# Two rearrangements in layer 0 of a two-layer decoder kernel: the residual addition on GpSimd moved behind a batch's last selection, two weights quantised in pieces over four batches

## The chip, the cores and the metric

The kernel runs on one Trainium2 chip, as one program on 8 cores. Each core has TensorE (matrix products), VectorE, ScalarE, GpSimd and SyncE, which issues the DMAs; the rows call them PE, DVE, ACT, POOL and SP. The metric is the device time in microseconds of the slowest core.

## The reference

The input `x` has 8 batches of 512 tokens of 256 features; a context `ctx_1024` has the same shape. Two decoder layers of three parts each are applied, every part as `x = x + part(layernorm(x))`:

```python
x = x + _L0_attn_ref(_layernorm(x, axis=-1), L0_attn_Wqkv, L0_attn_conv_w, ...)
x = x + _L0_xattn_ref(_layernorm(x, axis=-1), ctx_1024, L0_xattn_Wq, ...)
x = x + _L0_ffn_ref(_layernorm(x, axis=-1), L0_ffn_clip_x, L0_ffn_clip_down, ...)
x = x + _L1_attn_ref(_layernorm(x, axis=-1), L1_attn_Wq, L1_attn_Wk, ...)
x = x + _L1_xattn_ref(_layernorm(x, axis=-1), ctx_1024, ctx_1024, L1_xattn_Wq, ...)
x = x + _L1_ffn_ref(_layernorm(x, axis=-1), L1_ffn_w_gate, L1_ffn_w_up, L1_ffn_w_down)
```

What matters here is layer 0. `_L0_attn_ref` is causal attention with 16 heads of 16 over keys and values compressed four to one by a grouped convolution, followed by an output projection and the real part of a Fourier transform over features and tokens. `_L0_xattn_ref` lets each query attend to one key only (there are as many keys as queries), so it comes to a projection of the context plus a bias. `_L0_ffn_ref` fake-quantises its activations by one maximum over all batches, and its three weights by row:

```python
def _weight_fake_quant(w):
    scale = jnp.max(jnp.abs(w), axis=1, keepdims=True) / QMAX
    return jnp.clip(_ste_round(w / scale), -QMAX - 1.0, QMAX) * scale
```

## The kernel before, in words

Because of that one maximum, every core computes layer 0's attention and cross attention for all 8 batches (`layer0_mixing`, L211), and the batch of its own last. Then come the quantised feed-forward (`quantised_ffn`), layer 1's two attentions for the core's own batch (`own_batch`) and the last feed-forward (`fp4_ffn`).

`layer0_mixing` is written by hand: one program for each engine, each a loop over the batches `b`, with semaphores between them. An engine works strictly in the order of its program. TensorE (L790 to L856) does for batch b the scores, in four rounds n (`scores`, L674), and the products with the values (`values`, L697); between them lie the projections of batch b + 1 (`keys_values`, `queries`), cross attention of b (`cross`), the Fourier transform of b - 1 (`project_z`, `transform`), and, late in the turn, the row rounds of b + 1 (`row_round`, L638). These compute scores in another layout, from which VectorE takes each row's maximum (`maxima`, L888): four calls, then `minus_maxima`. The maxima are turned by TensorE and copied by ScalarE (`copy_ntop`, L514, the copy is L517) at the start of the next turn, and every exponential needs them. ScalarE takes the exponentials of a round in two halves (L527).

GpSimd's program is L453 to L482. For each round, `mask(b, n)` (L437) zeroes the keys in the future by two `affine_select` (L443), the selections; `values(b, n)` waits for both. Between the masks GpSimd takes the roots of the variances (`root`, helper at L1656 and L1658) and, once in a turn, `add_bias(b - 1)` (L428): two additions of 128x1024 elements, one of the residual stream as loaded (L433), one of the biases (L435). `add_transform(b - 1)`, one turn later on VectorE, waits for both.

SP's program is L389 to L411. In turn b it issues `load_x(b + 4)`, `load_residual(b + 2)`, which waits for the first of `add_bias(b)`'s additions, since the buffer is then free, `load_ctx(b + 2)`, and in turn 1 `load_weight(2)`, which waits for the second weight to be through quantisation, for there is one buffer `raw` for the raw weights.

VectorE's program is L1062 to L1127. In turn b: `turn_n(b - 1, 3)`, `divide`, `turn_o` and `fold` of b - 1, `add_transform(b - 2)`, `keys_values(b + 1)`, `moments(b + 3)` as long as there is such a batch, `turn_n(b, 0)`, `next_moments(b - 2)`, `turn_n(b, 1)`, `divide(b, 0)`, `turn_o(b, 0)`, `shifts(b + 3)`, `turn_n(b, 2)`, the first `maxima(b + 1)`, `next_peak(b - 2)` (L995, seven short operations from L1003 to L1014, GpSimd's root among their inputs), the other maxima and `minus_maxima`. `turn_n(b, n)` (L921) empties the PSUM bank PV, for which `values(b, n + 1)` waits. Behind the loop follow the folds, transforms and peaks of the last batches (L1118 to L1127).

`quantise_weight(n)` (L1017 to L1036) takes a weight of `raw`: the maximum of each row (L1024), its reciprocal and two small scalings (L1026 to L1029), the scaling of the rows (L1032, six instructions of 256 columns for the first two weights, two of 704 for the third), a clip (L1034) and a subtraction (L1036). It is called in turn 0 for the first weight (gate), in turn 1 ahead of `turn_n(1, 2)` for the second (up), and at the end of turn 2 for the third (down). TensorE needs the quantised weights (`turn_weight`, L744) in turns 6 and 7 and behind the loop.

Of the kernel before, what the change touches and what calls it, by code (L numbers as in the profile page):

```python
# [14 lines left out]
ALU = mybir.AluOpType  # L15
ACT = mybir.ActivationFunctionType
AX = mybir.AxisListType
# [31 lines left out]
QMAX = 127.0  # L49
# [15 lines left out]
ROUND = 1.5 * 2 ** 23  # L65
# [17 lines left out]
PT_RING = 3  # L83

XIN_RING = 3

# [122 lines left out]
def layer0_mixing(nc, ins, g):  # L211
# [9 lines left out]
    with Stage(nc) as ctx:  # L221
# [134 lines left out]
        def _(sp):  # L356
# [47 lines left out]
            for b in range(B):  # L404
                if b + XIN_RING + 1 < B:
                    load_x(b + XIN_RING + 1)
                if b + 2 < B:
                    load_residual(b + 2)
                    load_ctx(b + 2)
                if b == 1:  # L410
                    load_weight(2)  # L411

        @block.gpsimd
        def _(pool):
# [52 lines left out]
            for b in range(B):  # L467
                if b + 1 < B:
                    end_keys(b + 1)
                mask(b, 0)  # L470
                mask(b, 1)
                if b + 3 < B:
                    root(b + 3, 0, aggr, eps_done, rstd_done)
                if b:
                    add_bias(b - 1)
                mask(b, 2)
                if b >= 2:
                    root(b - 2, 1, aggr2, eps2_done, rstd2_done)
                mask(b, 3)
            add_bias(B - 1)  # L480
            for b in (B - 2, B - 1):
                root(b, 1, aggr2, eps2_done, rstd2_done)  # L482
# [376 lines left out]
        def _(dve):  # L859
# [61 lines left out]
            def turn_n(b, n):  # L921

                dve.wait_ge(pv_done.sem, pv_done.at(b, n + 1))
                dve.transpose(nt[:, n, :, :].rearrange("p a c -> p (a c)"), PV[:, :]).then_inc(nd_turned.sem, 1)  # L924
# [89 lines left out]
                dve.tensor_copy(mr[:, :, 1::2], rstd[:, 1, :].unsqueeze(2).broadcast_to([P, TT, copies])).then_inc(kept.sem, 1)  # L1014
                dve.wait_ge(kept.sem, kept.at(b, 1))

            def quantise_weight(n):  # L1017

                rows = raw[:, 0:FT * D if n < 2 else KT * F].rearrange("p (t n) -> p t n", t=FT if n < 2 else KT)
                nt = rows.shape[1]  # L1020
                dve.wait_ge(raw_in.sem, 16 * min(2 * n + 2, 5))
                dve.wait_ge(raw_padded.sem, 1)
                base = weight_steps(n)
                dve.tensor_reduce(w_scale[:, n, 0:nt], rows, AX.X, ALU.max, apply_absolute_value=True).then_inc(w_step.sem, 1)  # L1024
                dve.wait_ge(w_step.sem, base + 1)
                dve.reciprocal(w_inv[:, n, 0:nt], w_scale[:, n, 0:nt]).then_inc(w_step.sem, 1)  # L1026
                dve.wait_ge(w_step.sem, base + 2)
                dve.tensor_scalar(w_inv[:, n, 0:nt], w_inv[:, n, 0:nt], QMAX, None, ALU.mult).then_inc(w_step.sem, 1)
                dve.tensor_scalar(w_scale[:, n, 0:nt], w_scale[:, n, 0:nt], 1.0 / QMAX, None, ALU.mult).then_inc(w_step.sem, 1)  # L1029
                dve.wait_ge(w_step.sem, base + 4)  # L1030
                for t in range(nt):
                    dve.tensor_scalar(rows[:, t, :], rows[:, t, :], w_inv[:, n, t:t + 1], ROUND, ALU.mult, ALU.add).then_inc(w_step.sem, 1)  # L1032
                dve.wait_ge(w_step.sem, base + 4 + nt)
                dve.tensor_scalar(rows, rows, ROUND + QMAX, ROUND - QMAX - 1, ALU.min, ALU.max).then_inc(w_step.sem, 1)  # L1034
                dve.wait_ge(w_step.sem, base + 5 + nt)
                dve.tensor_scalar(q_weights[n][:, :].rearrange("p (t n) -> p t n", t=nt), rows, ROUND, None, ALU.subtract).then_inc(w_step.sem, 1)  # L1036

            def last_rows():

# [38 lines left out]
            for b in range(B):  # L1078
                more = b + 1 < B
                if b:  # L1080
                    turn_n(b - 1, 3)
                weigh_last(b)
                if b:
                    divide(b - 1, 1)
                    turn_o(b - 1, 1)
                    fold(b - 1)
                else:
                    quantise_weight(0)
                if b >= 2:
                    add_transform(b - 2)  # L1090
                if more:
                    keys_values(b + 1)
                if b + 3 < B:
                    moments(b + 3, 0, bn, aggr)
                turn_n(b, 0)
                if b >= 2:
                    next_moments(b - 2)
                turn_n(b, 1)
                divide(b, 0)
                turn_o(b, 0)  # L1100
                if b + 3 < B:
                    shifts(b + 3)
                if b == 1:
                    quantise_weight(1)
                turn_n(b, 2)
                if more:
                    maxima(b + 1, 0, (0, 1, 2))
                if b >= 2:
                    next_peak(b - 2)
                if more:  # L1110
                    maxima(b + 1, 0, (3,))
                if more:
                    maxima(b + 1, 1, (0, 1, 2))
                    maxima(b + 1, 1, (3,))
                    minus_maxima(b + 1)
                if b == 2:
                    quantise_weight(2)
            turn_n(B - 1, 3)  # L1118
            divide(B - 1, 1)
            turn_o(B - 1, 1)  # L1120
# [1547 lines left out]
```

## Time and profile before

| | us |
|---|---|
| median of 3 runs | 691.33 |
| lowest and highest run | 690.88, 691.43 |
| profiled execution, its own time | 690.66 |
| its span, slowest core (core 3) | 688.9 |
| spans of the 8 cores | 685.3 to 688.9 |

The times of the runs are whole executions; the span of the profiled execution goes from the first to the last instruction of its slowest core, and all rows below are from that core, with times from the start of its span. Over the span TensorE is busy for 76%, VectorE for 70%, ScalarE and GpSimd for 35% each, DMA moves 38 GB/s in the mean. `layer0_mixing`'s loop takes the stretch from about 75 to 375 us. As the engines there wait for each other in a ring, the shares say little; what a late instruction costs is read from the timeline of the engines, batch by batch.

### The profile page before, as it was taken

Reading aid. Unit: us, or ns where it says so; the run is one execution under the profiler, and the core shown is the slowest. Engines: PE = TensorE matmul, PEld = TensorE weight load, DVE = VectorE, ACT = ScalarE, POOL = GpSimd, SP = SyncE. Lnnn points to the kernel's source line nnn. Section 1 sums busy time; section 2 is a strip of 40 time slices with the busy share of each in tenths; the row PEclk is TensorE's granted clock in tenths of the full one; section 3 lists DMA queues with packets and bytes.
Section 4 is the critical chain, followed back from the end, with each engine's and each line's share of the span. In section 5 each row is a group of like instructions: output and inputs, shape, how many; then the busy total and the mean of one; then the engine's idle time right before and its main releaser. Section 6 shows DMA issues by size and latency. Waiting matters only on the chain. (4 is left out here: it accounts for less than half of the span.)

```text
span 688.9 us, 9420 instructions; the slowest of 8 cores (685.3 to 688.9 us)
## 1 busy us (share of the span) xinstructions
PE 526.6 (76%) x3488; PEld 287.5 (42%) x3488; DVE 481.0 (70%) x964; ACT 241.6 (35%) x386; POOL 237.8 (35%) x230
## 2 busy tenths in 40 slices
PE   3597989898879989999876257886487896373895
PEld 3343445452634536464524222342232433242463
DVE  1512857679696876969698858887759587645582
ACT  0112343525234342625333048885210651020121
POOL 0200231707127180716174157784110232211341
PEclk9877899999989989999969559998589998678799
DMA  7531020202002010101000068100000000000000
GB/s 202 144 112 32 0 74 1 93 1 98 37 1 92 1 61 2 61 2 61 2 0 1 0 117 263 38 1 0 1 0 1 1 2 1 0 0 1 0 0 31
DMA packets 15459, 26.52 MB, mean 38 GB/s; under 512 B 3845, under 2 KB 9390, under 8 KB 15286
## 3 DMA queue, kind: packets, MB, share of 16 engines
q1 hardware_dynamic: 15414, 25.92, 12.7%
q8 instruction: 28, 0.46, 0.3%
q14 instruction: 17, 0.14, 0.1%
HBM read 24.85 MB, written 1.33 MB: 38 GB/s over the span
## 5 line engine op out<-in xcount | busy, mean ns | idle before, releaser
L443 POOL TENSOR_SCALAR_AFFINE_SELECT pt<-pt 128x1024 f32<-128x1024 f32 x64 | 71.0, 1131 | 164.4 <-ACT pt L527 164.2
L527 ACT ACTIVATE pt<-psum 128x1024 f32<-128x1024 f32 x64 | 62.1, 1023 | 56.4 <-PE psum L684 56.4
L894 DVE TENSOR_REDUCE top<-psum 128x8 f32<-128x264 f32 (+1 forms) x64 | 50.3, 827 | 45.1 <-PE psum L657 44.9
L620 PE MATMUL psum<-wckv,xt 128*128 128x512 f32 x128 | 69.0, 678 | 0.8 <-ACT xt L499 0.8
L620 PEld LDWEIGHTS psum<-wckv,xt 128*128 128x128 f32 x128 | 38.1, 314 | 21.4 <-issue 12.4
L706 PE MATMUL psum<-pt,v 128*32 128x512 f32 x256 | 37.1, 652 | 12.7 <-POOL pt L443 9.7
L1358 POOL TENSOR_TENSOR h<-up,gate 128x512 f32<-128x512 f32 x32 | 40.7, 1290 | 11.9 <-ACT up L1514 11.4
L682 PE MATMUL psum<-qt,kpad 32*128 32x512 f32 x256 | 39.0, 681 | 2.3 <-ACT pt L527 2.3
L652 PE MATMUL psum<-kpad,qt 32*128 32x258 f32 (+3 forms) x512 | 30.3, 351 | 8.9 <-DVE top L894 2.9
L1508 ACT ACTIVATE gate<-psum,sw 128x512 f32<-128x512 f32 (+1 forms) x48 | 33.0, 696 | 10.2 <-PE psum L1476 5.1
L924 DVE STREAM_TRANSPOSE nt<-psum 128x512 f32<-128x512 f32 x32 | 22.6, 706 | 17.1 <-PE psum L706 16.9
L740 PE MATMUL psum<-wvo,ctx_t 128*128 128x256 f32 x128 | 34.2, 413 | 0.0
L1476 PE MATMUL psum<-xqt,q_wg 128*128 128x512 bf16 (+1 forms) x96 | 31.9, 417 | 2.6 <-ACT xqt L1492 1.8
L1408 DVE TENSOR_REDUCE hmax<-h 128x1 f32<-128x512 f32 (+1 forms) x48 | 30.2, 675 | 4.2 <-POOL h L1358 4.1
L1476 PE MATMUL psum<-xqt,q_weight 128*128 128x512 bf16 (+1 forms) x96 | 31.1, 408 | 0.0
L1822 POOL TENSOR_SCALAR_AFFINE_SELECT d_pt<-d_pt 128x512 f32<-128x512 f32 x16 | 11.9, 767 | 53.8 <-ACT d_pt L1866 53.8
L628 PE MATMUL psum<-xt,wq 128*128 128x512 f32 x64 | 29.5, 603 | 0.0
L740 PEld LDWEIGHTS psum<-wvo,ctx_t 128*128 128x128 f32 x128 | 24.7, 203 | 11.0 <-issue 7.5
L652 PEld LDWEIGHTS psum<-kpad,qt 32*128 32x128 f32 x512 | 18.2, 194 | 22.7 <-DVE top L894 13.0
L1866 ACT ACTIVATE d_pt<-psum 128x1024 f32<-128x1024 f32 (+1 forms) x24 | 19.8, 881 | 11.0 <-PE psum L1983 11.0
L2122 DVE TENSOR_REDUCE d_top<-psum 128x4 f32<-128x1536 f32 (+3 forms) x12 | 22.5, 1928 | 0.9 <-PE psum L1951 0.9
L1514 ACT ACTIVATE up<-psum,sw 128x512 f32<-128x512 f32 x32 | 22.5, 702 | 0.4 <-PE psum L1476 0.3
(340 smaller groups left out, 1101.6 us busy)
## 6 DMA issues: line engine op xcount, KB each, us to landing
xin<-in_x SPq DMA_DIRECT2D x8, 512.0 KB, 6.0
ctx_t<-in_ctx_t SPq DMA_DIRECT2D x8, 512.0 KB, 4.6
xres<-in_x_mirrored SPq DMA_DIRECT2D x8, 512.0 KB, 3.7
rot<-in_rot SPq DMA_DIRECT2D x1, 1024.0 KB, 11.1
raw_weight<-in_l0f_down SPq DMA_DIRECT2D x1, 704.0 KB, 6.3
f_raw<-in_l1f_down SPq DMA_DIRECT2D x1, 704.0 KB, 9.8
raw_weight<-in_l0f_gate SPq DMA_DIRECT2D x1, 640.0 KB, 5.4
raw_weight<-in_l0f_up SPq DMA_DIRECT2D x1, 640.0 KB, 4.8
```

Of the source, the lines that this page charges most:

```text
L443: pool.affine_select(out=p, in_=p, pattern=[[0, 2], [1, S]], compare_op=ALU.is_ge, fill=0.0, base=1, channel_multiplier=-CF).then_inc(mask ...
L527: act.activation(pt[:, n % 2, 2 * i:2 * i + 2, :], quad[:, 2 * i:2 * i + 2, :], ACT.Exp, scale=D ** -0.5)\
L620: last = pe.matmul(KV[:, :], xt[:, k, i:i + CF * (NC - 1) + 1:CF], wckv[:, i, k, :], start=i == 0 and k == 0, stop=i == CF - 1 and k == KT ...
L652: pe.matmul(scores_of(r, t), qt[group(r), b % 2, f, P * t:P * (t + 1)], kpad[group(r), b % 2, f, :, 0:nk], start=t == tiles[0], stop=False ...
L682: pe.matmul(quad[:, r, :], kpad[group(r), b % 2, f, e, 0:NC], qt[group(r), b % 2, f, :], start=True, stop=False)
L706: last = pe.matmul(PV[group(r), :], v[:, b % 2, 8 * f + 2 * r + e, :], pt[:, n % 2, r, :], start=True, stop=True)
L740: last = pe.matmul(TA[:, D * (t % 2):D * (t % 2 + 1)], ctx_t[:, b % 2, k, P * t:P * (t + 1)], wvo[:, k, :], start=k == 0, stop=k == KT - 1)
L894: last = dve.tensor_reduce(top[:, t, :, 2 * f:2 * f + 2], quad[:, :, OFF[t]:OFF[t] + 2 * nk].rearrange("p r (e k) -> p r e k", e=2), AX.X, ...
L1358: pool.tensor_tensor(h[:, i, :], up[:, n, :], gate[:, i % GATES, :], ALU.mult).then_inc(pool_h.sem, 1)
L1408: dve.tensor_reduce(hmax[0:FR[i], FT * b + i:FT * b + i + 1], h[0:FR[i], i, :], AX.X, ALU.max, apply_absolute_value=True).then_inc(hmax_do ...
L1476: done = pe.matmul(pb[j + 2 * (i % PRODUCTS)][0:n, :], w[:, k, P * i:P * i + n], xqt[:, b % 2, k, :], start=k == 0, stop=k == KT - 1)
L1508: act.activation(gate[0:n, i % GATES, :], pb[2 + 2 * (i % PRODUCTS)][0:n, :], ACT.Silu, scale=sw[0:n, 0, i:i + 1])\
```

## The change

GpSimd's `add_bias(b - 1)` moves from between `mask(b, 1)` and `mask(b, 2)` to behind `mask(b, 3)`. `quantise_weight` gets three parts: 0 is the maximum to the small scalings, 1 the scaling of the rows, 2 the clip and the subtraction. The first weight still has all three in turn 0. Of the other two, `WEIGHT_PARTS` gives the parts (n, part) to turns: (1, 0) and (1, 1) to turn 1, (1, 2) to turn 2, (2, 0) to turn 3, (2, 1) to turn 4, (2, 2) to turn 5, each behind `turn_n(b, 2)` and ahead of the first `maxima(b + 1)`. SP's `load_weight(2)` moves from turn 1 to turn 2.

```diff
--- before.py
+++ after.py
@@ -83,6 +83,8 @@
 PT_RING = 3
 
 XIN_RING = 3
+
+WEIGHT_PARTS = ((), ((1, 0), (1, 1)), ((1, 2),), ((2, 0),), ((2, 1),), ((2, 2),), (), ())
 
 
 
@@ -407,7 +409,7 @@
                 if b + 2 < B:
                     load_residual(b + 2)
                     load_ctx(b + 2)
-                if b == 1:
+                if b == 2:
                     load_weight(2)
 
         @block.gpsimd
@@ -471,12 +473,12 @@
                 mask(b, 1)
                 if b + 3 < B:
                     root(b + 3, 0, aggr, eps_done, rstd_done)
-                if b:
-                    add_bias(b - 1)
                 mask(b, 2)
                 if b >= 2:
                     root(b - 2, 1, aggr2, eps2_done, rstd2_done)
                 mask(b, 3)
+                if b:
+                    add_bias(b - 1)
             add_bias(B - 1)
             for b in (B - 2, B - 1):
                 root(b, 1, aggr2, eps2_done, rstd2_done)
@@ -1014,26 +1016,30 @@
                 dve.tensor_copy(mr[:, :, 1::2], rstd[:, 1, :].unsqueeze(2).broadcast_to([P, TT, copies])).then_inc(kept.sem, 1)
                 dve.wait_ge(kept.sem, kept.at(b, 1))
 
-            def quantise_weight(n):
+            def quantise_weight(n, part):
 
                 rows = raw[:, 0:FT * D if n < 2 else KT * F].rearrange("p (t n) -> p t n", t=FT if n < 2 else KT)
                 nt = rows.shape[1]
-                dve.wait_ge(raw_in.sem, 16 * min(2 * n + 2, 5))
-                dve.wait_ge(raw_padded.sem, 1)
                 base = weight_steps(n)
-                dve.tensor_reduce(w_scale[:, n, 0:nt], rows, AX.X, ALU.max, apply_absolute_value=True).then_inc(w_step.sem, 1)
-                dve.wait_ge(w_step.sem, base + 1)
-                dve.reciprocal(w_inv[:, n, 0:nt], w_scale[:, n, 0:nt]).then_inc(w_step.sem, 1)
-                dve.wait_ge(w_step.sem, base + 2)
-                dve.tensor_scalar(w_inv[:, n, 0:nt], w_inv[:, n, 0:nt], QMAX, None, ALU.mult).then_inc(w_step.sem, 1)
-                dve.tensor_scalar(w_scale[:, n, 0:nt], w_scale[:, n, 0:nt], 1.0 / QMAX, None, ALU.mult).then_inc(w_step.sem, 1)
-                dve.wait_ge(w_step.sem, base + 4)
-                for t in range(nt):
-                    dve.tensor_scalar(rows[:, t, :], rows[:, t, :], w_inv[:, n, t:t + 1], ROUND, ALU.mult, ALU.add).then_inc(w_step.sem, 1)
-                dve.wait_ge(w_step.sem, base + 4 + nt)
-                dve.tensor_scalar(rows, rows, ROUND + QMAX, ROUND - QMAX - 1, ALU.min, ALU.max).then_inc(w_step.sem, 1)
-                dve.wait_ge(w_step.sem, base + 5 + nt)
-                dve.tensor_scalar(q_weights[n][:, :].rearrange("p (t n) -> p t n", t=nt), rows, ROUND, None, ALU.subtract).then_inc(w_step.sem, 1)
+                if part == 0:
+                    dve.wait_ge(raw_in.sem, 16 * min(2 * n + 2, 5))
+                    dve.wait_ge(raw_padded.sem, 1)
+                    dve.tensor_reduce(w_scale[:, n, 0:nt], rows, AX.X, ALU.max, apply_absolute_value=True).then_inc(w_step.sem, 1)
+                    dve.wait_ge(w_step.sem, base + 1)
+                    dve.reciprocal(w_inv[:, n, 0:nt], w_scale[:, n, 0:nt]).then_inc(w_step.sem, 1)
+                    dve.wait_ge(w_step.sem, base + 2)
+                    dve.tensor_scalar(w_inv[:, n, 0:nt], w_inv[:, n, 0:nt], QMAX, None, ALU.mult).then_inc(w_step.sem, 1)
+                    dve.tensor_scalar(w_scale[:, n, 0:nt], w_scale[:, n, 0:nt], 1.0 / QMAX, None, ALU.mult).then_inc(w_step.sem, 1)
+                elif part == 1:
+                    dve.wait_ge(w_step.sem, base + 4)
+                    for t in range(nt):
+                        dve.tensor_scalar(rows[:, t, :], rows[:, t, :], w_inv[:, n, t:t + 1], ROUND, ALU.mult, ALU.add).then_inc(w_step.sem, 1)
+                else:
+                    dve.wait_ge(w_step.sem, base + 4 + nt)
+                    dve.tensor_scalar(rows, rows, ROUND + QMAX, ROUND - QMAX - 1, ALU.min, ALU.max).then_inc(w_step.sem, 1)
+                    dve.wait_ge(w_step.sem, base + 5 + nt)
+                    dve.tensor_scalar(q_weights[n][:, :].rearrange("p (t n) -> p t n", t=nt), rows, ROUND, None, ALU.subtract)\
+                       .then_inc(w_step.sem, 1)
 
             def last_rows():
 
@@ -1085,7 +1091,8 @@
                     turn_o(b - 1, 1)
                     fold(b - 1)
                 else:
-                    quantise_weight(0)
+                    for part in range(3):
+                        quantise_weight(0, part)
                 if b >= 2:
                     add_transform(b - 2)
                 if more:
@@ -1100,9 +1107,9 @@
                 turn_o(b, 0)
                 if b + 3 < B:
                     shifts(b + 3)
-                if b == 1:
-                    quantise_weight(1)
                 turn_n(b, 2)
+                for n, part in WEIGHT_PARTS[b]:
+                    quantise_weight(n, part)
                 if more:
                     maxima(b + 1, 0, (0, 1, 2))
                 if b >= 2:
@@ -1113,8 +1120,6 @@
                     maxima(b + 1, 1, (0, 1, 2))
                     maxima(b + 1, 1, (3,))
                     minus_maxima(b + 1)
-                if b == 2:
-                    quantise_weight(2)
             turn_n(B - 1, 3)
             divide(B - 1, 1)
             turn_o(B - 1, 1)
```

## Rows read from the trace of the kernel before

**Rows 1.** Timeline of ScalarE: the copies of the turned maxima (L517), batches 1 to 6. Columns: start us, us, engine, line.

```profile
109.71 0.60 ACT L517 ACTIVATE ntop_t<-psum 128x512 bf16<-128x512 bf16 x1
147.87 0.60 ACT L517 ACTIVATE ntop_t<-psum 128x512 bf16<-128x512 bf16 x1
187.66 0.60 ACT L517 ACTIVATE ntop_t<-psum 128x512 bf16<-128x512 bf16 x1
231.52 0.60 ACT L517 ACTIVATE ntop_t<-psum 128x512 bf16<-128x512 bf16 x1
272.31 0.60 ACT L517 ACTIVATE ntop_t<-psum 128x512 bf16<-128x512 bf16 x1
307.18 0.60 ACT L517 ACTIVATE ntop_t<-psum 128x512 bf16<-128x512 bf16 x1
```

**Rows 2.** Timeline of TensorE, batches 1, 4 and 5; in brackets idle before, and releaser.

```profile
130.85 1.07 PE L706 MATMUL psum<-pt,v 128*32 128x512 f32 x8 [1.62 <-POOL pt L443]
...
254.28 1.94 PE L706 MATMUL psum<-pt,v 128*32 128x512 f32 x8 [3.24 <-POOL pt L443]
...
298.46 0.72 PE L652 MATMUL psum<-kpad,qt 32*128 32x258 f32 x8
```

**Rows 3.** Windows, batches 4 and 5: stretch, us, each engine's busy time, granted clock, DMA.

```profile
254.00:260.00 6.00, 5.72 (x26) 3.80 (x27) 0.96 (x3) 0.02 (x1) 3.63 (x6) 0.51 0.00 0
...
288.00:294.00 6.00, 6.00 (x47) 3.26 (x40) 5.48 (x7) 4.19 (x5) 5.92 (x6) 1.00 0.43 175
```

**Rows 4.** Timeline of VectorE, late in batch 5.

```profile
292.90 0.72 DVE L924 STREAM_TRANSPOSE nt<-psum 128x512 f32<-128x512 f32 x1
296.50 1.91 DVE L894 TENSOR_REDUCE top<-psum 128x8 f32<-128x264 f32 x3 [2.88 <-PE psum L657]
298.33 0.23 DVE L1003 TENSOR_TENSOR ext<-ext,mv 128x4 f32<-128x4 f32 x2
...
299.52 1.23 DVE L894 TENSOR_REDUCE top<-psum 128x8 f32<-128x1032 f32 x1
```

**Rows 5.** Timeline of GpSimd, batch 5: first addition and last mask.

```profile
284.84 2.35 POOL L433 TENSOR_TENSOR x<-x,xres 128x1024 f32<-128x1024 f32 x1
...
293.36 2.05 POOL L443 TENSOR_SCALAR_AFFINE_SELECT pt<-pt 128x1024 f32<-128x1024 f32 x2
```

**Rows 6.** Timeline of VectorE, end of batch 7 and the fold behind it.

```profile
363.14 1.01 DVE L1003 TENSOR_TENSOR ext<-ext,mv 128x4 f32<-128x4 f32 x2
...
367.31 0.72 DVE L924 STREAM_TRANSPOSE nt<-psum 128x512 f32<-128x512 f32 x1 [1.50 <-PE psum L706]
...
371.45 2.57 DVE L956 TENSOR_TENSOR ee<-even 128x258 f32<-128x258 f32 x1
```

**Rows 7.** Timeline of GpSimd over the same stretch.

```profile
363.01 2.05 POOL L443 TENSOR_SCALAR_AFFINE_SELECT pt<-pt 128x1024 f32<-128x1024 f32 x2
371.31 2.43 POOL L433 TENSOR_TENSOR own_x<-own_x,xres 128x1024 f32<-128x1024 f32 x1 [6.25 <-ACT own_x L540]
```

**Rows 8.** Timeline of VectorE: quantising, first weight (one row) and second.

```profile
79.32 3.25 DVE L1032 TENSOR_SCALAR raw_weight<-raw_weight,w_inv 128x256 f32<-128x256 f32 x6
...
130.73 1.74 DVE L1024 TENSOR_REDUCE w_scale<-raw_weight 128x6 f32<-128x1536 f32 x1
...
133.06 1.67 DVE L1032 TENSOR_SCALAR raw_weight<-raw_weight,w_inv 128x256 f32<-128x256 f32 x6
134.77 0.96 DVE L1034 TENSOR_SCALAR raw_weight<-raw_weight 128x1536 f32<-128x1536 f32 x1
```

**Rows 9.** Timeline of VectorE, batch 2: `turn_n(2, 1)`.

```profile
166.18 0.71 DVE L924 STREAM_TRANSPOSE nt<-psum 128x512 f32<-128x512 f32 x1
```

**Rows 10.** Timeline of SP, turn 1: issues of a residual and the third weight.

```profile
165.73 0.33 SPq L367 DMA_DIRECT2D xres<-in_x_mirrored  x1
...
166.87 0.43 SPq L381 DMA_DIRECT2D raw_weight<-in_l0f_down  x1
```

**Rows 11.** DMA issues, the third weight: KB, us from issue to landing.

```profile
raw_weight<-in_l0f_down SPq DMA_DIRECT2D x1, 704.0 KB, 6.3
```

## The prediction

> **What bounds the kernel now.** The change lies in `layer0_mixing`, so I read that stage, first by batches. Each batch copies its turned maxima once on ScalarE (L517); I call the start of that copy T. From batch 5 to 6 T advances by 34.87 us; from 1 to 2 by 38.16, then 39.79, 43.86 and 40.79 [rows 1]. Against 34.87, batches 1 to 4 lose 3.3, 4.9, 9.0 and 5.9 us, 23.1 in all. That is what any change here can win.
>
> Next, TensorE's timeline. In batches 1 and 3 it waits 1.6 us for GpSimd's selection before the third `values` (L706), in 2 and 4 3.2 us; one of each stands in [rows 2], of two each. `mask(b, 2)` comes late because `root` and the 4.7 us of `add_bias` are ahead of it on GpSimd. After the longer wait the granted clock is 0.51, the level of 1.2 GHz, for 6 us; in batch 5 it is 1.00, 2.4 GHz [rows 3]. Batch 4 loses 5.9 us of which 3.2 are the wait, so that clock costs 2.7; in batch 2 the same sum leaves 1.7. The 1.6 us wait leaves the matmul behind it at 1.07 us against 1.94 behind the longer one [rows 2]: at 2.4 GHz. The rest, 1.7 us in batch 1 and 7.4 in batch 3, I put down to a weight quantised in one piece on VectorE in each of them.
>
> Last, the slack of VectorE late in a batch. In batch 5 `turn_n(b, 2)` ends at T + 21.3, the first `maxima` starts at T + 24.2 and ends at T + 26.1, and `next_peak` runs until the next `maxima` at T + 27.2 [rows 4]. TensorE's next row round (L652) starts at T + 26.15, 0.05 us behind the first maxima [rows 2]. So VectorE has 2.9 us of slack before the first maxima and none behind it: what comes later there is TensorE's delay one for one.
>
> **The move of add_bias.** Removed: its two additions, 2.35 us each [rows 5], ahead of `mask(b, 2)`. In batches 5 and 6, without `root(b + 3)`, the mask was already early enough; now it is everywhere. The waits of 1.6 to 3.2 us and their clock are gone: 1.6 in batch 1, 4.9 in 2, 1.6 in 3, 5.9 in 4. Added: the two additions follow `mask(b, 3)`, which ends at T + 23.1 in batch 5 [rows 5] and a little sooner with GpSimd free. They run from about T + 22.9 to 25.3 and 25.3 to 27.7. `add_transform(b)` wants them one batch later, at T + 7 of that batch: nothing waits. The next mask is due after T + 5 of the next batch: covered.
>
> But GpSimd and VectorE exclude each other. `fold`'s L956, 258 columns, took 2.57 us, where 1536 columns (L1034) take 0.96 [rows 8]: a GpSimd addition had started 0.14 us before it, and it ended 0.28 us after that addition. `next_peak`'s L1003, 128x4, took 1.01 us in batch 7, where GpSimd was selecting, and 0.23 in batch 5 without [rows 4, 6, 7]. The six scalings (L1032) of the first weight took 3.25 us, those of the second 1.67 [rows 8]; two selections lay over the first. Reductions and transposes keep their lengths under the same selections, and I take them as free. The Trainium skill, "SBUF — State Buffer", "SBUF: two separate sides", says that a VectorE operation with two SBUF inputs or in a two-port mode and a GpSimd operation shut each other out for the whole instruction. The rows agree as far as they go; by the page GpSimd's `root` blocks as well, which no row here shows: an estimate by the page is 0.2 us more in batches 2 and 4, 0.4 on the sum, and I leave it out.
>
> So `next_peak`, due at T + 26.0, now meets the second addition and starts at T + 27.7: 1.6 us, which TensorE then stands idle, in each of batches 2 to 6, also in 5 and 6 that lose nothing now.
>
> **The pieces.** Durations: maximum 1.74, six scalings 1.67 in all, clip 0.96, and the subtraction the same [rows 8]; the third weight has 1408 columns for 1536 and is taken a tenth shorter. Each scaling excludes GpSimd [rows 8]; clip and subtraction, of the same kind, are taken alike. Where two or more follow each other, an addition gets in between, since the two engines take turns.
>
> - Batch 1, pieces (1, 0) and (1, 1): the maximum runs T + 21.3 to 23.05, the reciprocal to 23.3, the next one waits for the first addition (25.3), the first scaling for the second (27.7), and the six end at 29.1. The maxima start 4.9 us late (alone, some 4.0 us of work in 2.9 of slack, it would be 1.1). TensorE stands 4.9 us and the clock falls as behind the 3.2: 2.4, between 1.7 and 2.7. Loss 7.3.
> - Batch 2, (1, 2): turn_n(b, 1) stands at T + 18.3 there [rows 9], for VectorE also takes the moments of batch 5; turn_n(b, 2) then ends near T + 22.7. Clip behind the selection to 23.7, addition to 25.9, subtraction to 26.75: maxima 2.5 late; next_peak 0.4 more. An idle time of 2.5 lies between 1.6 (clock kept) and 3.2 (lost): half of 2.4 on top. Loss 4.0.
> - Batch 3, (2, 0): its data. `load_weight(2)` is now in SP's turn 2, behind `load_residual(4)`, which waits for the first addition of add_bias(2). That was in mid batch; it is now T3 + 25.3. The weight's transfer is issued 1.14 us after the residual's [rows 10] and lands 6.3 us later [rows 11]: T3 + 32.7. VectorE waits for it in front of the maxima from T3 + 22.7, although nothing needs this weight before batch 7. With 2.1 us for the piece, the maxima start at T3 + 34.8, 10.6 late. TensorE stands 10.6 us; clock 2.4. Loss 13.0. Behind these on SP are only load_x(7) and later residuals, wanted at T4 + 12 and after: covered.
> - Batch 4, (2, 1): two scalings with an addition between: 2.0 late, 0.4 at next_peak, half the clock's price. Loss 3.6.
> - Batch 5, (2, 2): clip and subtraction fit into the 2.9 us around the selection, but push the additions back by 1.2, so next_peak is held until T + 28.9: loss 2.5.
> - Batch 6: next_peak alone, 1.6.
> - Batch 7 and the tail: add_bias(6) now runs from mask(7, 3) (363.0) [rows 7] on. VectorE is there with next_peak(5) (363.1) and then turn_n(7, 3) (367.3) [rows 6], the head of the chain that ends the stage. Two additions hold next_peak to about 369.6: 2.3 late; the fold behind it meets add_bias(7) as today, with 0.6 less of a wait. Loss 1.7.
>
> **The sum.** Losses after: 7.3 + 4.0 + 13.0 + 3.6 + 2.5 + 1.6 + 1.7 = 33.7, against 23.1 now: 10.6 us slower. The profiled execution took 690.66 us (span 688.9), 0.67 under the median of 691.33; so 701.3 by it, 701.9 by the median. I say 701.6. Nothing outside this stage changes; the later stages start later as a whole.
>
> Bounds: the clock's price per long stall is 0 to 2.7, so batches 2 and 4 each run from -1.2 to +1.5, batch 1 and 3 each to -2.4 or +0.3; the landing may differ by a fifth, 1.3 either way; in each stall the order in which the two engines take the ports moves one addition, 2.4. Together some -7 to +7.
>
> **Rivals.**
> 1. *The ports cost little; faster.* Place: the 22.9 to 27.7 stretch. If VectorE's short operations slip in between GpSimd's, batch 1 loses 1.1, 2 0.3, 4 to 6 and the tail nothing, and batch 3 keeps 13.0 for its data: 14.4 against 23.1, 8.7 faster, 682.6. It decides if the blocked time at each addition is under 0.7 us on average. For: most small operations in the trace run at 0.16. Against: both examples above are blocked to the end. Chance 0.12.
> 2. *The third weight is there in time.* If batch 3 paid only for its piece and next_peak (2.3 for 13.0), the time would be 691: no change. Against it stands the order of SP's program, which nothing can overtake. 0.05.
> 3. *Every stall halves the clock and the additions get in once more* (at the moves after L1028 or within next_peak, 2.4 each in two batches): about 5 more, 707. 0.18.
> 4. *A partial lock*, half the price in each batch: 695. 0.1.
> The forecast: 0.55.
>
> **How the numbers follow.** A measurement of this kernel can tell about 0.2%, 1.4 us, from no change. Faster: rival 1, 0.12. Same: rival 2, 0.05. Slower: the rest, 0.83. The range 693 to 709 takes in the forecast with its bounds and rivals 3 and 4, and leaves out rival 1 and 2.
>
> **What would show it.** T steps of about 42, 39, 48, 38.5, 37.4 and 36.5 for batches 1 to 6; no TensorE wait for GpSimd at L706; 10 us of idle VectorE before L1024 in batch 3, released by a DMA, issued on SP behind the residual of batch 4; L1003 of some 1.7 us or more in each batch from 2 on; L1032 of over 2 us in batch 1; TensorE idle before L652 with VectorE's `top` as releaser and PEclk near 0.5 behind it in batches 1 and 3. The forecast is wrong if L1003 stays at 0.2 under an addition, or if the steps of batches 5 and 6 remain at 34.9.

## The result, and the profile after

The changed kernel takes 707.45 us (median of 3 runs, 707.30 to 708.06) against 691.33: 16.1 us slower, a ratio of 1.024 with a 95% interval of 1.0224 to 1.0255. The profiled execution took 708.06 us (its own time before: 690.66). Its slowest core is core 5 with a span of 706.3 us, and all rows of after are from that core unless another is named. In some runs of several kernels one die shows a lower granted clock and the time is longer; the times and ratios of the experiments are of the other runs (674.2 us, in the last expectation, is the median with them of a kernel whose other runs have 672.9). Up to the quantising, line numbers are 2 higher than before: the copy of the turned maxima is L519, the row round L654, `maxima` L896, the additions L435 and L437.

First the starts of the copy, timeline of ScalarE, batches 1 to 7; they answer to [rows 1].

```profile
109.10 0.60 ACT L519 ACTIVATE ntop_t<-psum 128x512 bf16<-128x512 bf16 x1
151.54 0.60 ACT L519 ACTIVATE ntop_t<-psum 128x512 bf16<-128x512 bf16 x1
191.74 0.60 ACT L519 ACTIVATE ntop_t<-psum 128x512 bf16<-128x512 bf16 x1
242.55 0.60 ACT L519 ACTIVATE ntop_t<-psum 128x512 bf16<-128x512 bf16 x1
279.29 0.60 ACT L519 ACTIVATE ntop_t<-psum 128x512 bf16<-128x512 bf16 x1
318.05 0.60 ACT L519 ACTIVATE ntop_t<-psum 128x512 bf16<-128x512 bf16 x1
355.79 0.60 ACT L519 ACTIVATE ntop_t<-psum 128x512 bf16<-128x512 bf16 x1
```

Their differences, less the floor of 34.87 (the step of an undisturbed batch), give each batch's loss. TensorE's waits in the row rounds say how much of a loss is idle time, timeline of TensorE (in brackets: idle before, releaser), batches 1 to 6 in order.

```profile
140.03 1.24 PE L654 MATMUL psum<-kpad,qt 32*128 32x258 f32 x8 [4.80 <-DVE top L896]
180.12 0.72 PE L654 MATMUL psum<-kpad,qt 32*128 32x258 f32 x8 [2.45 <-DVE top L896]
229.92 1.24 PE L654 MATMUL psum<-kpad,qt 32*128 32x258 f32 x8 [12.05 <-DVE top L896]
270.25 0.72 PE L654 MATMUL psum<-kpad,qt 32*128 32x258 f32 x8 [1.57 <-DVE top L896]
310.32 1.67 PE L654 MATMUL psum<-kpad,qt 32*128 32x66 f32 x24 [2.43 <-DVE s_last L899]
348.07 1.84 PE L654 MATMUL psum<-kpad,qt 32*128 32x66 f32 x24 [1.42 <-DVE s_last L899]
```

And the granted clock (the last column but two) in the 6 us behind each of the six waits, windows of core 5, then of core 7 behind the fourth wait and of core 1 behind the last:

```profile
141.00:147.00 6.00, 6.00 (x56) 4.77 (x49) 1.91 (x4) 0.60 (x1) 0.00 (x0) 0.52 0.02 5
181.00:187.00 6.00, 6.00 (x49) 4.89 (x50) 2.88 (x9) 0.60 (x1) 0.00 (x0) 0.50 0.58 208
232.00:238.00 6.00, 6.00 (x48) 4.99 (x49) 2.35 (x5) 0.60 (x1) 0.00 (x0) 0.50 0.00 0
272.00:278.00 6.00, 5.58 (x65) 4.24 (x65) 3.85 (x6) 1.20 (x2) 0.00 (x0) 1.00 0.03 10
310.00:316.00 6.00, 5.68 (x57) 4.46 (x58) 2.41 (x6) 0.60 (x1) 0.00 (x0) 0.72 0.00 0
349.00:355.00 6.00, 4.44 (x48) 3.20 (x40) 3.37 (x6) 0.60 (x1) 0.00 (x0) 0.79 0.01 3
```

```profile
269.00:275.00 6.00, 6.00 (x49) 4.94 (x49) 3.13 (x5) 0.60 (x1) 0.00 (x0) 0.50 0.11 43
```

```profile
347.00:353.00 6.00, 3.35 (x45) 2.27 (x35) 4.52 (x10) 1.35 (x3) 0.00 (x0) 1.00 0.01 3
```

| batch | before, us | forecast | measured | of it idle | rest |
|---|---|---|---|---|---|
| 1 | 3.3 | 7.3 | 7.6 | 4.80 | 2.8 |
| 2 | 4.9 | 4.0 | 5.3 | 2.45 | 2.9 |
| 3 | 9.0 | 13.0 | 15.9 | 12.05 | 3.9 |
| 4 | 5.9 | 3.6 | 1.9 | 1.57 | 0.3 |
| 5 | 0 | 2.5 | 3.9 | 2.43 | 1.5 |
| 6 | 0 | 1.6 | 2.9 | 1.42 | 1.4 |
| 7, tail | 0 | 1.7 | 3.7 | | |
| sum | 23.1 | 33.7 | 41.2 | | |

The waits for GpSimd at the third `values` [rows 2] are gone. The last line above the sum is the stretch from T7 to the start of the last fold's last addition (L962, L960 before), 38.4 us where it was 34.7; "the end of the last fold" means this point below. The table is core 5's: idle times are nearly the same on all cores except in batch 3, the rest is not, as the part on the prediction shows. 41.2 less 23.1 is 18.1 us; T1 comes 0.6 earlier (109.10 for 109.71), which makes 17.5, and the spans differ by 17.4. The whole difference lies in this stage.

Where the idle time of batch 1 comes from, timeline of VectorE and then of GpSimd:

```profile
132.30 1.99 DVE L1031 TENSOR_SCALAR w_inv<-w_inv 128x6 f32<-128x6 f32 x1
...
134.40 3.76 DVE L1036 TENSOR_SCALAR raw_weight<-raw_weight,w_inv 128x256 f32<-128x256 f32 x6
138.08 1.90 DVE L896 TENSOR_REDUCE top<-psum 128x8 f32<-128x264 f32 x3
```

```profile
131.91 2.35 POOL L435 TENSOR_TENSOR x<-x,xres 128x1024 f32<-128x1024 f32 x1
134.34 2.35 POOL L437 TENSOR_TENSOR x<-x,x_bias 128x1024 f32<-128x1024 f32 x1
```

L1031 has six columns and took 1.99 us: it ends with the first addition (134.29 and 134.26). The first of the six scalings ends with the second addition, and so 1.67 us [rows 8] became 3.76. The maxima start at T + 29.0, where 29.1 was forecast.

Batch 3, timeline of VectorE, then of SP:

```profile
225.96 1.62 DVE L1027 TENSOR_REDUCE w_scale<-raw_weight 128x2 f32<-128x1408 f32 x1 [11.73 <-DMA raw_weight<-in_l0f_down]
```

```profile
216.95 0.33 SPq L369 DMA_DIRECT2D xres<-in_x_mirrored  x1
...
218.24 0.43 SPq L383 DMA_DIRECT2D raw_weight<-in_l0f_down  x1
```

The residual's transfer is issued at T + 25.2 (forecast 25.3), the weight's 1.29 later, and it lands 7.7 us after its issue, where [rows 11] had 6.3. VectorE stands 11.7 us in front of the maxima.

Batch 6 shows `next_peak` alone, timeline of VectorE, then of GpSimd:

```profile
342.24 1.91 DVE L896 TENSOR_REDUCE top<-psum 128x8 f32<-128x264 f32 x3 [2.88 <-PE psum L659]
344.07 1.67 DVE L1005 TENSOR_TENSOR ext<-ext,mv 128x4 f32<-128x4 f32 x2
```

```profile
343.30 2.35 POOL L437 TENSOR_TENSOR x<-x,x_bias 128x1024 f32<-128x1024 f32 x1
```

The first L1005 is held to the end of the addition, 1.4 us more than its 0.23 for two [rows 4]. The three maxima over it, from PSUM, keep their length.

### The profile page after: what moved, and what is told of

Read it like the earlier page. It is cut to its first block and busy times, and to the rows that moved or that the text cites. A ratio compares the mean times of both kernels' runs of the same rounds, so it can differ in the third digit from the quotient of the medians.

```text
span 706.3 us, 9420 instructions; the slowest of 8 cores (698.5 to 706.3 us)
## 1 busy us (share of the span) xinstructions
PE 531.4 (75%) x3488; PEld 295.4 (42%) x3488; DVE 493.9 (70%) x964; ACT 240.8 (34%) x386; POOL 239.0 (34%) x230
## 5 line engine op out<-in xcount | busy, mean ns | idle before, releaser
L445 POOL TENSOR_SCALAR_AFFINE_SELECT pt<-pt 128x1024 f32<-128x1024 f32 x64 | 69.2, 1103 | 180.6 <-ACT pt L529 180.4
L896 DVE TENSOR_REDUCE top<-psum 128x8 f32<-128x264 f32 (+1 forms) x64 | 50.2, 826 | 42.7 <-PE psum L659 42.6
L622 PE MATMUL psum<-wckv,xt 128*128 128x512 f32 x128 | 67.4, 664 | 0.8 <-ACT xt L501 0.8
L654 PE MATMUL psum<-kpad,qt 32*128 32x258 f32 (+3 forms) x512 | 35.2, 399 | 32.6 <-DVE top L896 23.1
L654 PEld LDWEIGHTS psum<-kpad,qt 32*128 32x128 f32 x512 | 21.5, 228 | 46.5 <-DVE top L896 30.8
L742 PE MATMUL psum<-wvo,ctx_t 128*128 128x256 f32 x128 | 39.1, 458 | 0.0
L684 PE MATMUL psum<-qt,kpad 32*128 32x512 f32 x256 | 37.1, 649 | 2.1 <-ACT pt L529 2.1
L742 PEld LDWEIGHTS psum<-wvo,ctx_t 128*128 128x128 f32 x128 | 28.2, 232 | 12.5 <-issue 7.5
## 6 DMA issues: line engine op xcount, KB each, us to landing
f_raw<-in_l1f_down SPq DMA_DIRECT2D x1, 704.0 KB, 10.4
```

What stands on the lines that cost most here:

```text
L445: pool.affine_select(out=p, in_=p, pattern=[[0, 2], [1, S]], compare_op=ALU.is_ge, fill=0.0, base=1, channel_multiplier=-CF).then_inc(mask ...
L622: last = pe.matmul(KV[:, :], xt[:, k, i:i + CF * (NC - 1) + 1:CF], wckv[:, i, k, :], start=i == 0 and k == 0, stop=i == CF - 1 and k == KT ...
L654: pe.matmul(scores_of(r, t), qt[group(r), b % 2, f, P * t:P * (t + 1)], kpad[group(r), b % 2, f, :, 0:nk], start=t == tiles[0], stop=False ...
L684: pe.matmul(quad[:, r, :], kpad[group(r), b % 2, f, e, 0:NC], qt[group(r), b % 2, f, :], start=True, stop=False)
L742: last = pe.matmul(TA[:, D * (t % 2):D * (t % 2 + 1)], ctx_t[:, b % 2, k, P * t:P * (t + 1)], wvo[:, k, :], start=k == 0, stop=k == KT - 1)
L896: last = dve.tensor_reduce(top[:, t, :, 2 * f:2 * f + 2], quad[:, :, OFF[t]:OFF[t] + 2 * nk].rearrange("p r (e k) -> p r e k", e=2), AX.X, ...
```

## The experiments

Eight kernels ran. Theory at their start: three causes add up, (a) VectorE waits in batch 3 for data that SP issues late, (b) additions behind the last mask hold VectorE's pieces and `next_peak`, (c) a wait of TensorE can lower its clock afterwards. The main rival was that the pieces themselves are the loss and the move is harmless.

**Load the third weight in turn 1 again.**

```diff
-                if b == 2:
+                if b == 1:
                     load_weight(2)
```

> The changed kernel with load_weight(2) back in SP's turn 1. Theory (the third weight's data is late, for its load stands behind the moved addition): VectorE's wait of 11.7 us before L1027 in batch 3 goes, batch 3 steps by some 38 us instead of 50.8, and the time falls by 12 to 13 us, to about 695. The other batches stay. Rival (the ports alone make the change slow, the load would be hidden anyway): no more than 2 us fall, 705 or more.

Measured: 691.23 us, 0.9998 (0.9984 to 1.0011) of the kernel before. Batch 3's step is 36.3 us on every core, where it was 50.81; most other steps are as in the change. So 16 us, the whole visible loss, go with this one line. More came back than expected, since the step fell to 36.3 and not to 38. What is left in this kernel is a draw between (b) and what the change wins.

**The pieces without the move.** `add_bias` back between `mask(b, 1)` and `mask(b, 2)`, all else as changed.

```diff
+                if b:
+                    add_bias(b - 1)
                 mask(b, 2)
                 if b >= 2:
                     root(b - 2, 1, aggr2, eps2_done, rstd2_done)
                 mask(b, 3)
-                if b:
-                    add_bias(b - 1)
```

> The changed kernel with add_bias back between mask(b, 1) and mask(b, 2), so the pieces and the load in turn 2 alone. Theory (the pieces cost only together with the moved additions): the 1.6 and 3.2 us waits for GpSimd are back in batches 1 to 4, the pieces take 1 us in batch 1 and 1 to 2 in batch 3, batches 5 and 6 step by 34.9: 686, faster than before. Rival (the pieces are too long for the gap before the first maxima by themselves): 698 or more.

Measured: 686.74 us, 0.9931 (0.9908 to 0.9953): faster than before by 4.8 us. Here `load_weight(2)` stands in turn 2 too, and costs nothing on TensorE: the residual's buffer is free in mid batch, VectorE waits at most 2.6 us for the weight in batch 3 (1.4 on core 0), and no row round waits behind it. Batch 1 on core 0, timeline of VectorE: the same piece, with no addition near it.

```profile
131.25 0.17 DVE L1031 TENSOR_SCALAR w_inv<-w_inv 128x6 f32<-128x6 f32 x1
...
131.53 1.67 DVE L1036 TENSOR_SCALAR raw_weight<-raw_weight,w_inv 128x256 f32<-128x256 f32 x6
```

The main rival falls: the pieces win, and (a) needs the move as well as the line of SP.

**The move without the pieces**: the kernel before, with `add_bias` behind `mask(b, 3)`.

```diff
-                if b:
-                    add_bias(b - 1)
                 mask(b, 2)
...
                 mask(b, 3)
+                if b:
+                    add_bias(b - 1)
```

> The kernel before with add_bias moved behind mask(b, 3) and nothing else. Theory (the additions stand in the way of next_peak and of the second weight): no wait of TensorE for GpSimd, but L1003 takes 1.6 us in batches 2 to 6, batch 1 loses 7 to 8, the fold at the end 2 to 4: 695, slower than before by some 4. Rival (the move by itself wins the waits for GpSimd, about 10 us, and the pieces spoil it): 681.

Measured: 701.45 us, 1.0143 (1.0104 to 1.0183). The expectation was 6.5 us too low. On core 6, the slowest, batches 4 to 6 take 37.76 each. Timelines of VectorE, GpSimd and TensorE there in batch 4, and the window behind the wait:

```profile
263.99 1.67 DVE L1003 TENSOR_TENSOR ext<-ext,mv 128x4 f32<-128x4 f32 x2
```

```profile
263.22 2.35 POOL L435 TENSOR_TENSOR x<-x,x_bias 128x1024 f32<-128x1024 f32 x1
```

```profile
267.99 1.32 PE L652 MATMUL psum<-kpad,qt 32*128 32x66 f32 x24 [1.41 <-DVE s_last L897]
```

```profile
268.00:274.00 6.00, 6.00 (x58) 4.56 (x59) 2.47 (x4) 0.60 (x1) 0.00 (x0) 0.72 0.02 9
```

The wait is the 1.4 us of one held instruction; the step is 2.9 over the floor. The other 1.5 go with the clock of 0.72 behind it. I had held that such a short wait leaves the clock alone, in the forecast and again here. Nor does it always fall: in batch 2 all cores wait 1.4 us, and five step by 36.3 there, one by 37.8 and two by 39.3.

**Only one addition with full length.** The change with the second addition cut to the first feature of each token, so that most of the biases are left out of the residual.

```diff
-                pool.tensor_tensor(xr, xr, x_bias[:, :, :], ALU.add).then_inc(bias_added.sem, 1)
+                pool.tensor_tensor(xr[:, :, 0:1], xr[:, :, 0:1], x_bias[:, :, 0:1], ALU.add).then_inc(bias_added.sem, 1)
```

> The changed kernel with the second addition cut to one column of each token (the bias is left out of the residual, all but its first column). Theory (each addition shuts VectorE out for its whole length): L1005 back at 0.2 us, six scalings in batch 1 at 1.7 instead of 3.8, batches 1, 2, 4, 5 and 6 together 13 to 16 us less, about 692. Rival (GpSimd's additions do not hold VectorE; the new order of its program is the cost): only what GpSimd itself had on the path, 704 or more.

Measured: 693.98 us, 1.0041 (1.0028 to 1.0053), 2 us over the expectation. On core 5 the steps are 38.88, 40.21, 50.74, 36.41, 35.19 and 34.86 where the change has 42.44, 40.20, 50.81, 36.74, 38.76 and 37.74. So on this core the second addition costs 3.6 us in batches 1 and 5, 2.9 in 6 and 0.3 in 4, and nothing in 2 and 3, where VectorE is late or idle while it runs: 10.4 us, where 13 to 16 were expected; another 3.3 come back in the tail. In batch 6 the step is the floor. In batch 1 TensorE now waits 2.71 us on every core, and the steps still run from 37.5 to 41.7. Core 3, timeline of TensorE and the window behind the wait:

```profile
136.47 0.72 PE L654 MATMUL psum<-kpad,qt 32*128 32x258 f32 x8 [2.71 <-DVE top L896]
```

```profile
138.00:144.00 6.00, 5.88 (x66) 4.61 (x66) 3.65 (x6) 1.20 (x2) 0.00 (x0) 1.00 0.04 16
```

Here 2.71 us leave the clock at 1.00 (step 37.50, the floor and no more than the wait); on core 1 the same window has 0.50 and the step is 41.67.

**The additions behind `next_peak`.** The first experiment's load, and in GpSimd's program a wait for the last of `next_peak`'s instructions ahead of the additions.

```diff
                 mask(b, 3)
+                if b >= 2:
+                    pool.wait_ge(kept.sem, kept.at(b - 2, 1))
                 if b:
                     add_bias(b - 1)
```

> The changed kernel with load_weight(2) back in SP's turn 1 and, on GpSimd, a wait for next_peak(b - 2) to be through ahead of add_bias(b - 1). Theory (the additions hold next_peak and the pieces of batches 2 to 6, and the short waits at half the clock add to it): against the variant with the load alone (691.4) batches 2 to 6 step by 34.9 to 35.7, 12 to 14 us less, 678. Batch 1 keeps its 42.5. Rival (next_peak's delay is a matter of GpSimd's root coming late, not of the additions): 691, or slower by the new wait.

Measured: 677.25 us, 0.9804 (0.9791 to 0.9817). Steps on core 1: 42.37, 35.23, 35.04, 34.85, 34.86 and 34.86. Batch 5, timeline of VectorE, then of GpSimd:

```profile
282.71 0.23 DVE L1007 TENSOR_TENSOR ext<-ext,mv 128x4 f32<-128x4 f32 x2
```

```profile
283.95 2.35 POOL L435 TENSOR_TENSOR x<-x,xres 128x1024 f32<-128x1024 f32 x1 [3.76 <-DVE mean_rstd L1018]
```

`next_peak` runs unheld and the additions start behind it. All work of the change is still done, some microseconds later on GpSimd, and 14.0 us against the first experiment are back: (b), together with what the clock does behind its waits, is shown. Batch 1 keeps its 7.5 of loss, as there is no `next_peak` to wait for in it.

**The same order of GpSimd without the pieces**: the kernel before, with the additions behind `mask(b, 3)` and that wait.

> The kernel before with add_bias moved behind mask(b, 3) and behind next_peak(b - 2). Theory: against the move alone (702.5) batches 2 and 4 to 6 step by 34.9, batch 3 keeps the third weight's 7.4; batch 1 stays at 42.6, for next_peak does not exist there; some 14 us less than the move alone, 688 to 690, so a little faster than before. Rival (the move itself costs, wherever the additions fall): near 702.

Measured: 690.17 us, 0.9981 (0.9960 to 1.0001), no difference that this measurement tells. Batches 2, 4, 5 and 6 are at 34.86; batches 1 and 3, with the whole weights on VectorE, take 42.6 to 46.2 and 43.6 to 47.1. The additions meet the scalings of batch 1 there too. So neither half is worth much alone: the move frees batches 2 and 4, the pieces batch 3 (35.0 us in the kernel with both), and batch 1 is freed by neither.

**A rearranged kernel.** Load in turn 1; the second weight whole in turn 1, ahead of `turn_n(1, 1)`, before the additions start; the third in turns 5 and 6; additions behind `next_peak` in turns 1 to 6, in their old place in turn 7.

```diff
-WEIGHT_PARTS = ((), ((1, 0), (1, 1)), ((1, 2),), ((2, 0),), ((2, 1),), ((2, 2),), (), ())
+WEIGHT_EARLY = ((), ((1, 0), (1, 1), (1, 2)), (), (), (), (), ((2, 1),), ())
+WEIGHT_PARTS = ((), (), (), (), (), ((2, 0),), ((2, 2),), ())
...
+                for n, part in WEIGHT_EARLY[b]:
+                    quantise_weight(n, part)
                 turn_n(b, 1)
```

> A version from the findings: additions behind next_peak in turns 1 to 6, in their old place in turn 7; the second weight in one piece in turn 1 ahead of turn_n(1, 1), where VectorE stands idle for 5 us; of the third, the maximum in turn 5 ahead of the maxima, the scaling in turn 6 ahead of turn_n(6, 1), clip and subtraction ahead of the maxima of turn 6; its load in SP's turn 1. Theory: all batches from 1 to 6 step by 35 us, 23 us less than before, 668 to 670. Rival (a wait not seen so far takes their place, or the clock falls elsewhere): 675 or more.

Measured: 672.94 us, 0.9750 (0.9734 to 0.9765). The steps of batches 1 to 6 are 34.8 to 35.5 on every core, as expected; the time is 3 us over the expected range, and turn 7 has them. From T7 to the end of the last fold it takes 34.7 us on two cores, 35.6 on two and 40.5 on four. Core 1 is one of the four, timelines of TensorE, VectorE and GpSimd:

```profile
338.41 1.94 PE L713 MATMUL psum<-pt,v 128*32 128x512 f32 x8 [8.53 <-DVE nt L931]
```

```profile
328.57 2.37 DVE L980 TENSOR_TENSOR x<-x,tr 128x258 f32<-128x258 f32 x1
330.86 2.56 DVE L982 TENSOR_TENSOR x<-x,tr 128x254 f32<-128x254 f32 x1
```

```profile
328.15 2.51 POOL L436 TENSOR_TENSOR x<-x,xres 128x1024 f32<-128x1024 f32 x1
330.73 2.41 POOL L438 TENSOR_TENSOR x<-x,x_bias 128x1024 f32<-128x1024 f32 x1
```

In their old place the additions now met `add_transform(5)`, whose L986 and L988 of the same size take 0.41 us each behind them, and `turn_n(7, 0)` behind it kept TensorE waiting 8.5 us. Why four cores only: on these TensorE has its first two `scores` of turn 7 at the full clock (1.14 us each, where the others have 2.09 for the second or for both), GpSimd is through their selections earlier, and the additions start at T7 + 9.0 and not at T7 + 12.4.

**The last turn's additions moved as well.**

```diff
-                if b == B - 1:
-                    add_bias(b - 1)
                 mask(b, 2)
...
-                if b and b < B - 1:
+                if b:
```

> The rearranged kernel, with the additions of the last turn (turn 7) moved too: behind mask(7, 3) and the wait for next_peak, as in turns 2 to 6. In the run of the rearranged kernel four cores had T7 to the end of the last fold at 40.5 us and the others at 34.7 to 35.6; on the slow four GpSimd's additions in their old place (L436 at 328.15, 2.51 us, and L438 at 330.73, 2.41 us, on core 1) overlapped VectorE's add_transform(5), whose L980 and L982 took 2.37 and 2.56 us in place of 1.26 each, and turn_n(7, 0) came late behind it, TensorE idle 8.5 us before L713. Theory (this overlap is what the last turn lost): the additions now stand behind next_peak, T7 to the fold's end is 34.5 to 37 us on every core, as it was in the run with the additions behind next_peak everywhere, and the slowest core's span falls from 671.6 to about 668: 670 to 671 us against 674.2. Rival (the last turn's loss comes from the clock, 0.50 on these cores from 326 us on, and the overlap only filled it): the four cores stay near 40 us and the time near 674. Second rival: in the last turn the moved additions delay the tail, since x(6) is needed soon after it: slower than 674.2.

Measured: 670.6 us, 0.9705 (0.9690 to 0.9720), the fastest of all. The time is where the theory had it, but not every core is: T7 to the fold's end is 38.1 us on six cores, 36.8 and 34.6 on the others, where I expected 34.5 to 37. Of the four cores three gained 2.5 us and one 6.0; of the others core 2 lost 3.3, the most. Core 1, timelines of TensorE and VectorE:

```profile
333.76 1.94 PE L711 MATMUL psum<-pt,v 128*32 128x512 f32 x8 [4.30 <-DVE nt L929]
```

```profile
346.81 2.38 DVE L937 TENSOR_TENSOR nt<-nt,w_last 128x64 f32<-128x64 f32 x1
...
352.98 2.30 DVE L956 COPY even<-ot 128x4 f32<-128x4 f32 x1
```

The 8.53 us before the second `values` became 4.30, with the granted clock at 0.50 from 326 to 338 us in both kernels: the overlap was 4.2 us of it on this core, the rival of the clock explains none of that part. The additions now hold the last divide instead, whose L937 takes 2.38 us. `turn_n(7, 0)` is still late: it starts at T7 + 14.2 on core 1, and at T7 + 12.5 on every core of the kernel before. In the trace these 1.7 us lie in the fold of batch 6: four of its instructions are held by selections on core 1 (1.01 to 1.29 us each), and two on core 6, where the first `scores` of the turn ran at half the clock, the second selections start 2.4 us later, and `turn_n(7, 0)` stands at T7 + 12.5.

## Why the prediction was right or wrong

**The sign and most mechanisms held, the size was too small.** I forecast 701.6 us; it is 707.45, inside the range, near its upper end. By the profiled executions 701.3 was expected and 708.06 came.

- *The floor and the waits for the mask*: right. No wait for GpSimd at the third `values` is left, and the last two kernels run within 0.6 us of the floor in batches 1 to 6.
- *Exclusion to the end of an instruction*: right, and the experiments show it twice over (the second addition shortened, the additions later). Rivals 1 and 4 fall. One of its signs did not come: L1003 (now L1005) was to take 1.7 us or more in each batch from 2 on, and does so in batch 6 alone (1.67). In 2, 4, 5 and 7 it takes 0.5 to 0.7 us and in 3, where the additions are over, 0.22; in 5 and 7 a later step of `next_peak` is the one held (L1008 with 2.32 us, L1010 and L1014 below). The rule cited from the Trainium skill ("SBUF — State Buffer", "SBUF: two separate sides") agrees with L1031's 1.99 us under an addition and L1007's 0.23 for two without one.
- *Batch 1*: 4.8 us idle for 4.9, loss 7.6 for 7.3. *Batch 4*: on core 5 TensorE idles 1.6 us, not 2.4, and the clock stayed at 1.00, where I had half its price: 1.9 for 3.6.
- *The third weight's data*: right in its mechanism, which the first experiment settles, and 2.9 us short in its size. 1.4 of that is the landing (7.7 for 6.3), the other 1.5 stands behind a wait of 12 us at a granted clock of 0.50: 3.9 for the 2.4 that I took for every long stall. On cores 1, 3, 4 and 7 it is 2.7 to 2.9, near the 2.4.
- *"An idle time of 1.6 keeps the clock"*, and half the price at 2.5: this is the step that failed. It made the price a matter of the wait's length, and stood on one row, batch 1 before [rows 2], at another place of the turn. Batch 2 was given half a price, 1.2, for what came to 2.9 (and 0.4 less of idle time beside it); 5 and 6 were given none for what came to 1.5 and 1.4 on core 5. Over all cores the same wait has several prices, and neither 1.6 us is safe nor 3.2 us always lost:

| kernel, batch | TensorE idle, us | step less floor and idle time, us |
|---|---|---|
| changed, 1 | 4.80 | 2.7 to 3.1 on all eight cores |
| changed, 2 | 2.45 | 2.9 on all eight |
| changed, 3 | 10.7 to 12.3 | 3.8 to 4.0 on four, 2.7 to 2.9 on four |
| changed, 4 | 1.57 | 0.3 on four, 1.3, 1.5 and twice 2.9 on the others |
| changed, 5 | 2.43 | 1.5 on six, 2.8 on two |
| changed, 6 | 1.42 | 1.4 on four, 0 on four |
| one addition, 1 | 2.71 | 1.3 on four, 0 on two, 2.8 and 4.1 on one each |
| pieces alone, 2 | 3.24 | 0.1 on five, 1.6, 1.7 and 2.6 on the others |

- *The tail*: 3.7 for 1.7 (3.7 on four cores, 2.4 on three, nothing on core 1). I let two additions hold `next_peak`, to 369.6 or T7 + 27.5, and they did, but later, timeline of VectorE in batch 7, then of GpSimd:

```profile
380.71 2.30 DVE L1010 TENSOR_TENSOR ext<-ext,rstd 128x4 f32<-128x4 f32 x1
...
383.23 2.21 DVE L1014 TENSOR_TENSOR peak<-peak,ext 128x1 f32<-128x1 f32 x1
```

```profile
380.63 2.35 POOL L435 TENSOR_TENSOR x<-x,xres 128x1024 f32<-128x1024 f32 x1
383.06 2.36 POOL L437 TENSOR_TENSOR x<-x,x_bias 128x1024 f32<-128x1024 f32 x1
```

L1010 ends with the first addition and L1014 with the second, which puts `turn_n(7, 3)` at T7 + 29.8 for 25.2 before: 4.6 us late for the 2.3 forecast, of which 0.9 come back in the fold. What the forecast left out is that the whole end of the turn comes later: the additions start at T7 + 24.8, not at T7 + 23.0. It begins in the fold of batch 6, timelines of VectorE and GpSimd:

```profile
362.64 1.29 DVE L961 TENSOR_TENSOR oe<-odd 128x254 f32<-128x254 f32 x1
```

```profile
362.61 2.23 POOL L445 TENSOR_SCALAR_AFFINE_SELECT pt<-pt 128x1024 f32<-128x1024 f32 x2 [0.51 <-ACT pt L529]
```

L961 and L962 take 1.29 and 1.26 us under the second selections, where 0.41 is their time alone; four instructions of this fold are held, and two were before. `turn_n(7, 0)` starts at T7 + 14.2 for 12.5, and TensorE waits 4.89 us for it where it waited 2.02. The selections come early because the first two `scores` (L684) took 1.14 us each, for 2.09 before: a clock that falls later in the turn made these four cores slower. On the other four `turn_n(7, 0)` stands at T7 + 12.5.

Rival 3, at 707 us, is nearest to the time, but the fit is in part luck. It let the clock fall behind every stall, and it fell behind most; its second hold within `next_peak`, 2.4 us in two batches, did not come in batches 2 to 6, and the late landing of the third weight and the tail, which it did not have, made up for that. The sum of the table: batches 1, 2, 3, 5, 6 and the tail are 0.3, 1.3, 2.9, 1.4, 1.3 and 2.0 over the forecast, batch 4 is 1.7 under, 7.5 in all.

Open stays what decides, behind a wait of 1.4 to 3.2 us, whether and for how long the clock falls: cores with the same program and the same wait differ (windows of cores 5 and 7 for batch 4, of 5 and 1 for batch 6, above).

## What to carry to other kernels

Before work is moved on one engine, list what the other engines do in its new place, instruction by instruction: here 4.7 us of GpSimd were free in mid batch and cost VectorE up to 5 us late in it, and a wait for the neighbour's last short operation gave 14 us back. Look also for what waits for the moved step through a queue: one DMA line behind another's wait cost 16 us, with nothing needing its data for four batches. The clock behind a wait belongs in a forecast as a range, not as a price by the wait's length. And two edits that each lose or win little can be worth 3% together, once the place of each fits the other's.

## What the runs showed of the hardware

- The exclusion works both ways. In batch 2, timelines of VectorE and GpSimd:

```profile
173.96 1.25 DVE L1039 TENSOR_SCALAR raw_weight<-raw_weight 128x1536 f32<-128x1536 f32 x1
175.24 3.01 DVE L1041 TENSOR_SCALAR q_weight<-raw_weight 128x1536 bf16<-128x1536 f32 x1
```

```profile
174.36 3.07 POOL L435 TENSOR_TENSOR x<-x,xres 128x1024 f32<-128x1024 f32 x1
177.51 2.94 POOL L437 TENSOR_TENSOR x<-x,x_bias 128x1024 f32<-128x1024 f32 x1
```

  The additions take 3.07 and 2.94 us instead of 2.35, each behind one of VectorE's. A clip or subtraction is held like a scaling, and a copy of four columns in SBUF too (L956, 2.30 us for 0.16).
- A TensorE wait of given length has no one price, from 1.4 to 3.2 us (table above). Cores 1 and 5 both waited 1.4 us in batch 6; core 1's step is 36.31, the floor and the wait, core 5's 37.74 with a granted clock of 0.79 where core 1 has 1.00.
- Reductions from PSUM are not held: three `maxima` take 1.91 us under an addition, as without one.
- The same transfer of 704 KB took 7.7 us from issue to landing in the changed kernel and 6.3 before [rows 11].
